# Transformer layer on eight cores: one transpose copy on another engine, a longer ring of softmax tiles, two tiles made one

## The chip, the cores and the metric

The kernel runs on the eight cores of one Trainium2 chip, the same program on every core with other data. The metric is the device time of one launch in microseconds (us), that of the slowest core. PE is the matrix engine, DVE the vector engine, ACT the scalar engine; POOL and SP issue DMAs here. Each engine takes its own instructions in program order.

## The reference

One layer on x of 8192 x 4096 (one batch), in f32: attention with 32 query heads of 128 and a single K and V head, causal, and a linear layer with a mixture of eight low-rank experts, each behind a layer norm and with the residual added.

```python
x = x + attn(layernorm(x), wq, wk, wv, wo)
x = x + ffn(layernorm(x), W_base, b_base, W_router, lora_A, lora_B)
# attn
q = (x @ wq).reshape(B, T, 32, 128); k = x @ wk; v = x @ wv
probs = softmax(causal(q k^T / sqrt(128)))
return (probs v) @ wo
# ffn: top 2 of 8 experts of rank 16
return x @ W_base.T + b_base + 2 * sum_e w_e (x A_e^T) B_e^T
```

## The kernel before, in words

A token tile is 128 tokens. Core i owns the eight tiles 8k+i (k = 0 to 7, a "slot" each) and computes queries, attention and output for them; K and V of all 64 tiles are computed by every core. The list of work is written out by hand: `Sched.event` appends to an engine's list, and each event waits for the events named in `waits`. Since an engine works its list in order, the order in which events are made is the order on the engine.

Stage one (lines 385 to 597) goes over the 64 tiles p. `stageA(p)`: SP loads the tile (2 MB) into one of three buffers `xst`, DVE computes eight `bn_stats` pieces (L461) and aggregates them (L469), ACT makes ln and exp for 1/sqrt (L476, L479), DVE makes the shift (L482). `stageB(p)`: ACT normalises the left half of the tile to bf16 (L491) and DVE the right half (L494); PE makes 32 transposes into the single PSUM tile `ptx` (L506); two copies, `em_teA` (L518) and `em_teB` (L523), move it to `xnTq`, 16 of 32 chunks each; for every eighth tile two more copies (`em_spA` on ACT, L532, `em_spB` on DVE, L537) put the core's own tile, the spare-slot copy, into `xnT`. `stageB2(p)`: PE multiplies with V's weights (32 matmuls, `vps`, L553) and at every odd p with K's for two tiles (32 matmuls of 256 columns, `kps`, L567). `stageB3(p)`: ACT copies V (L576) and at odd p K (L580) out of PSUM. The loop runs, for each p, stageA(p), stageB3(p-4), stageB2(p-2), stageB(p-1), so that V's matmuls of tile p-2 wait for a copy of V that stands on ACT behind ln and exp of tile p.

Stage two projects the first 8 heads' queries in 16 half steps of 32 matmuls (`qps`, L634). Stage three, `add_attention` (L143), goes over 64 entries (8 groups of four heads times 8 slots); before each of the first 48 one more half step of the query projection is put in. An entry of slot k has 8k+8 key tiles, taken in batches of two: two score matmuls (L242), exp on ACT (one of 1024 columns, L265; for the first eight key tiles two of 512, L260) into the ring `at_uring` of NU tiles, and two PV matmuls (L282) one to two batches later. DVE adds up the denominators per group of six tiles in bf16 (L300, L307, L308) and then into `at_sacc` in f32 (L323); ahead of the last group it masks the diagonal tile (L295), for which the last PV matmuls wait. In the next entry PE sums `at_sacc` over partitions (L186), ACT copies the sum to `at_sden` (L193), DVE takes the reciprocal (L199) into `at_sinvb` and multiplies PV's result with it (`raw`, L205). An exp waits until the ring's tile is free, that is until the DVE addition and the PV matmul of the tile NU before it are done.

Stage four is the output projection (L711) with the residual (L731), stage five the second layer norm, and then the router, the experts and the linear layer (L1009).

Of the kernel before, what the change touches and what calls it, by code (L numbers as in the profile page):

```python
# [8 lines left out]
F32 = mybir.dt.float32  # L9
# [11 lines left out]
SCALE = 1.0 / float(np.sqrt(128.0))  # L21
SHIFT = -10.0
PADBIAS = -30000.0
NU = 12
EPS = 1e-5


# [115 lines left out]
def add_attention(sched, alloc, palloc, kT, V, qT, rawT, tri01, biasv, bias10,  # L143
# [3 lines left out]
    psum_s = palloc("at_psum_s", [128, 512], F32)  # L147
    uring = alloc("at_uring", [128, NU * 512], BF16)
    sacc = [alloc(f"at_sacc{i}", [128, 512], F32) for i in range(2)]
# [1 line left out]
    tq = alloc("at_tq", [128, 512], BF16)  # L151
    tr = alloc("at_tr", [128, 512], BF16)
    sden = [alloc(f"at_sden{i}", [128, 512], F32) for i in range(2)]
    sinvb = [alloc(f"at_sinvb{i}", [128, 512], F32) for i in range(2)]

    def qslice(g, k):
        off = (k * 32 + g * GH) * 128
# [2 lines left out]
    def u_t(gj, n=1):  # L160
        s = (gj % NU) * 512
        return uring[:, s:s + n * 512]
# [3 lines left out]
    fin = {}  # L166
# [4 lines left out]
    def ev_a(emit, waits=()):  # L171
        return sched.event("scalar", emit, waits)
# [15 lines left out]

    def make_sevac(x, f):
        waits = [f["ssum"]]  # L190
        if x - 2 in fin and "recip" in fin[x - 2]:
            waits.append(fin[x - 2]["recip"])
        f["sevac"] = ev_a(lambda s, x=x: s.copy(sden[x % 2][:], psum_s[:]), waits)  # L193

    def make_recip(x, f):
# [14 lines left out]
    for ei, (g, k) in enumerate(entries):  # L210
# [8 lines left out]
        f = {}  # L219
# [29 lines left out]
        def exp_event(bi):  # L249
            j0, b = bl[bi]  # L250
            gj = gj0 + j0
            waits = [s_ev[bi]]
            if gj + b - 1 >= NU:
                waits.append(st["pair_ev_by_gj"][gj + b - 1 - NU])
                waits.append(st["pv_ev_by_gj"][gj + b - 1 - NU])

# [70 lines left out]
        for b in range(nb):  # L327
            scores_event(b)
            exp_event(b)
            if fprev:  # L330
                if b == 0:
                    make_ssum(ei - 1, fprev)
                    make_sevac(ei - 1, fprev)
                elif b == 1:
                    make_recip(ei - 1, fprev)
                elif b == 2:
                    make_raw(ei - 1, fprev, *entries[ei - 1])
            if b >= 2:
                pv_event(b - 2)
            for gi in glast.get(b, []):  # L340
                tree_group(gi)
# [9 lines left out]
    f = fin[last]  # L351
    g, k = entries[last]
    make_ssum(last, f)
    make_sevac(last, f)
    make_recip(last, f)
    make_raw(last, f, g, k)
# [3 lines left out]
def build_nc():  # L360
# [16 lines left out]
    sched = Sched()  # L377
# [5 lines left out]
    with left:  # L383
# [22 lines left out]
                             waits=[ev_setup])  # L406
        ev_oc0 = sched.event("gpsimd", lambda g: g.memset(onechunk[:], 0.0))
        ev_oc = sched.event("gpsimd", lambda g: g.memset(onechunk[0:1, :], 1.0),
                            waits=[ev_oc0])
# [5 lines left out]
        def r1(name, shape, dtype):  # L415
# [20 lines left out]
            waits=consts, inc=16, sem="c_wkv")  # L436
# [49 lines left out]
        def stageB(p):  # L486
            q4, r4 = p // 2, p % 2
            wap = [ev_nm_l[p]]
            if p >= 2:
                wap.append(ev_tx[p - 2])  # L490
            ev_apA = sched.event("scalar", lambda s, p=p: s.activation(  # L491
                xn_bf[p % 2][:, 0:2048], xst[p % 3][:, 0:2048], AF.Identity,
                bias=negmur[p % 4][:], scale=rstd[p % 4][:]), waits=wap)
            ev_apB = sched.event("vector", lambda v, p=p: v.tensor_scalar(  # L494
                xn_bf[p % 2][:, 2048:4096], xst[p % 3][:, 2048:4096],
                rstd[p % 4][:], negmur[p % 4][:], OP.mult, OP.add), waits=wap)
            ev_apply[p] = ev_apB
            ev_applyA[p] = ev_apA
            wtx = [ev_apA, ev_apB]
            if p >= 1:  # L500
                wtx.append(ev_txevac[p - 1][0])
                wtx.append(ev_txevac[p - 1][1])

            def em_tx(t, p=p):
                for c in range(NCHUNK):
                    ins = t.transpose(ptx[:, c * 128:(c + 1) * 128],  # L506
                                      xn_bf[p % 2][:, c * 128:(c + 1) * 128], ident[:])
                return ins
            ev_tx[p] = sched.event("tensor", em_tx, waits=wtx)

            wtev = [ev_tx[p]]
            if q4 >= 1:
                wtev.append(ev_kv[q4 - 1])
            if p >= 2:
                wtev.append(ev_vmm[p - 2])

            def em_teA(s, r4=r4):
                return s.copy(  # L518
                    xnTq[:].rearrange("q (c n) -> q c n", c=NCHUNK)[:, 0:16, r4 * 128:(r4 + 1) * 128],
                    ptx[:].rearrange("q (c n) -> q c n", c=NCHUNK)[:, 0:16, :])  # L520

            def em_teB(s, r4=r4):
                return s.copy(  # L523
                    xnTq[:].rearrange("q (c n) -> q c n", c=NCHUNK)[:, 16:32, r4 * 128:(r4 + 1) * 128],
                    ptx[:].rearrange("q (c n) -> q c n", c=NCHUNK)[:, 16:32, :])
            ev_teA = sched.event("scalar", em_teA, waits=wtev)
            ev_teB = sched.event("scalar", em_teB, waits=[ev_teA])
            if p % 8 == 7:
                kslot = p // 8

                def em_spA(s, kslot=kslot):
                    return s.copy(  # L532
                        xnT[:].rearrange("q (c n) -> q c n", c=NCHUNK)[:, 0:16, kslot * 128:(kslot + 1) * 128],
                        ptx[:].rearrange("q (c n) -> q c n", c=NCHUNK)[:, 0:16, :])

                def em_spB(v, kslot=kslot):
                    return v.tensor_copy(  # L537
                        xnT[:].rearrange("q (c n) -> q c n", c=NCHUNK)[:, 16:32, kslot * 128:(kslot + 1) * 128],
                        ptx[:].rearrange("q (c n) -> q c n", c=NCHUNK)[:, 16:32, :])
                ev_teA = sched.event("scalar", em_spA, waits=[ev_teA])  # L540
                ev_teB = sched.event("vector", em_spB, waits=[ev_teB])
            ev_txevac[p] = (ev_teA, ev_teB)
# [40 lines left out]
        for p in range(NPOS):  # L583
            stageA(p)
            if p >= 4:
                stageB3(p - 4)
            if p >= 2:
                stageB2(p - 2)
            if p >= 1:
                stageB(p - 1)  # L590
        stageB3(NPOS - 4)
        stageB2(NPOS - 2)
        stageB3(NPOS - 3)
        stageB(NPOS - 1)
        stageB2(NPOS - 1)
        stageB3(NPOS - 2)
# [60 lines left out]
        def qready(g):  # L657
            e = ev_qev[4 * g + 3]
            assert e is not None, f"q outtile {4 * g + 3} not yet emitted"
            return e  # L660
        add_attention(
            sched,
            lambda n, s, d: p3.enter_context(nc.sbuf_tensor(n, s, d, side="right")),
# [28 lines left out]
        for os_ in range(8):  # L692
# [3 lines left out]
            else:  # L696
# [5 lines left out]
                waits=w, inc=16, sem=f"c_wo{os_ % 2}")  # L702
            for tt in range(8):
# [15 lines left out]
                if j >= 2:  # L719
# [6 lines left out]
                    waits=w, inc=16, sem=f"c_xs{tt % 2}")  # L726
                w = [ev_ymm[(os_, tt)], ev_xs[(os_, tt)]]
                if j >= 2:
# [4 lines left out]
                    waits=w)  # L733
# [4 lines left out]
                    waits=[ev_yev[(os_, tt)]], inc=16, sem=f"c_x2w{tt % 2}")  # L738
# [12 lines left out]
        for os_ in range(2):  # L751
# [3 lines left out]
                waits=(p4_tail if os_ == 0 else []), inc=16, sem=f"c_wb{os_ % 2}")  # L755
# [3 lines left out]
                waits=[], inc=16, sem=f"c_wbb{os_ % 2}")  # L759
# [21 lines left out]
        for tt in range(8):  # L781
# [5 lines left out]
            def em_st2(v, tt=tt):  # L787
                for c in range(8):
# [5 lines left out]
                                waits=[ev_s])  # L794
# [4 lines left out]
                waits=wln)  # L799
            ev_rs2 = sched.event("scalar", lambda s, tt=tt: s.activation(  # L800
                rstd2[tt % 2][:], lnv2[tt % 2][:], AF.Exp, bias=0.0, scale=-0.5),
                waits=[ev_l])
# [110 lines left out]
        for tt in range(8):  # L913
            w = [ev_lge]
            if prev_lgx is not None:
# [4 lines left out]
                                   waits=[ev_ltr])  # L920
# [65 lines left out]
        for os_ in range(8):  # L986
            if os_ >= 2:
# [4 lines left out]
                    waits=[ev_y2[(os_ - 2, 7)]], inc=16, sem=f"c_wb{os_ % 2}")  # L992
# [3 lines left out]
                    waits=[ev_y2[(os_ - 2, 7)]], inc=16, sem=f"c_wbb{os_ % 2}")  # L996
            for tt in range(8):
# [25 lines left out]
                if j >= 2:  # L1023
# [5 lines left out]
                    waits=w, inc=16, sem=f"c_x2r{tt % 2}")  # L1029
                w = [ev_y2[(os_, tt)], ev_x2r[(os_, tt)]]  # L1030
                if j >= 2:
# [4 lines left out]
                    waits=w)  # L1036
# [4 lines left out]
                    waits=[ev_y2ev[(os_, tt)]], inc=16, sem=f"c_out{tt % 2}")  # L1041
# [98 lines left out]
```

How the kernel before makes its waits and increments, by code:

```python
    def body(self, engine, eng_obj, sems):  # L84
        assert self.final
        for e in self.ev[engine]:
            for w in e.waits:
                assert w.idx is not None
                eng_obj.wait_ge(sems[w.sem], w.idx)
            ins = e.emit(eng_obj)
            assert ins is not None, f"emit returned None on {engine}"
            ins.then_inc(sems[e.sem], e.inc)
# [979 lines left out]
                @block.sync  # L1072
                def _(s):
                    sched.body("sync", s, sems)
                    for name in sorted(totals.keys()):
                        s.wait_ge(sems[name], totals[name])
```

## Time and profile before

| what | value |
|---|---|
| time, median of 2 runs | 4502.37 us (4393.13 and 4611.61) |
| profiled execution | 4399.36 us |
| its span, slowest core (4) | 4397.7 us |
| spans of the eight cores | 4362.3 to 4397.7 us |
| busy of the span: PE, DVE, ACT | 3217.3, 1952.9, 1795.6 us (73%, 44%, 41%) |
| mean granted clock of PE, eight cores | 0.888 to 0.894 |

The span goes from the first to the last instruction of a core. The granted clock is the share of full speed (2.4 GHz) that PE was given; 0.5 is 1.2 GHz. Busy time of PE is modelled and counts waits inside its pipeline.

### The profile page before, as it was taken

How to read it: one execution, taken by the hardware profiler on the slowest of the kernel's cores; microseconds unless marked ns; L12 is line 12 of the kernel's file. 1: busy time of each engine (PE TensorE's matmuls, PEld its weight loads, DVE VectorE, ACT ScalarE, POOL GpSimd, SP SyncE). 2: the span in 40 equal slices, each digit the busy share in tenths (PEclk: the TensorE clock that was granted, in tenths of full speed). 3: DMA queues.
4: the chain of work that ended last, by engine and by line, in shares of the span. 5: the costliest groups of instructions: out<-in, count | busy, mean ns of one | idle time of the engine just before them, and what ended most of it. 6: DMA issues, size and time to landing. Idle time of an engine off the chain costs nothing.

```text
span 4397.7 us, 52911 instructions; the slowest of 8 cores (4362.3 to 4397.7 us)
## 1 busy us (share of the span) xinstructions
PE 3217.3 (73%) x16306; PEld 1511.4 (34%) x16530; DVE 1952.9 (44%) x3513; ACT 1795.6 (41%) x2024; POOL 91.7 (2%) x70
## 2 busy tenths in 40 slices
PE   3555555478777778778778777777669995169999
PEld 3555555433222222222222222222234442124444
DVE  4555555303665656646556566777600012310001
ACT  3545554403565556647457456777600001200000
POOL 0000000000000000000000000000000000000000
PEclk9888888899999999999899898888889997579999
DMA  6554545364212122121211200000077777607774
GB/s 178 169 171 156 172 154 170 86 60 41 18 10 20 10 20 20 10 20 11 20 16 14 20 1 1 1 1 1 6 129 145 143 150 165 137 22 139 137 141 105
DMA packets 259088, 328.70 MB, mean 75 GB/s; under 512 B 145920, under 2 KB 216704, under 8 KB 249472
## 3 DMA queue, kind: packets, MB, share of 16 engines
q0 software_dynamic: 211008, 106.96, 20.3%
q1 hardware_dynamic: 47808, 218.33, 15.7%
q8 instruction: 145, 2.38, 0.2%
q14 instruction: 127, 1.04, 0.1%
HBM read 398.66 MB, written 33.55 MB: 98 GB/s over the span
## 4 chain that ended last, share of the span: by engine, by line
PE 47%; DVE 26%; issue 10%; DMA 8%; ACT 7%; DVEq 1%; ACTq 0%; SPq 0%; POOL 0%; POOLq 0%
PE qps L634 12%; PE y2ps L1009 10%; DVE at_tp L300 9%; PE vps L553 5%; DMA xsst<-xkv 5%; DVE at_sacc L323 5%; PE yps L711 4%; PE at_sps L242 4%; DVE at_tq L307 3%; DVE at_tr L308 3%; PE at_ppv L282 3%; PE ptx L506 3%; PE kps L567 3%; ACT xnTq L518 3%; DVE at_sinvb L199 2%
## 5 line engine op out<-in xcount | busy, mean ns | idle before, releaser
L265 ACT ACTIVATE at_uring<-at_sps,bias 128x1024 bf16<-128x1024 f32 x896 | 945.5, 1114 | 42.7 <-DVE at_tp L300 33.0
L282 PE MATMUL at_ppv<-at_uring,Vs 128*128 128x512 bf16 x2256 | 694.7, 389 | 333.0 <-DVE at_uring L295 304.6
L242 PE MATMUL at_sps<-qT,kTs 128*128 128x512 bf16 x2253 | 687.0, 386 | 133.0 <-ACT at_uring L260 54.8
L300 DVE TENSOR_TENSOR at_tp<-at_uring 128x512 bf16<-128x512 bf16 x1152 | 489.8, 425 | 299.2 <-ACT at_uring L260 176.0
L634 PE MATMUL qps<-xnT,wqbf 128*128 128x512 bf16 x2011 | 526.1, 424 | 47.1 <-issue 32.3
L553 PE MATMUL vps<-wkvbf,xnTq 128*128 128x128 bf16 x2048 | 215.9, 300 | 371.3 <-ACT Vs L576 347.7
L711 PE MATMUL yps<-xnT,qT 128*128 128x512 bf16 x2007 | 442.8, 380 | 57.1 <-issue 48.6
L1009 PE MATMUL y2ps<-ws,xnT 128*128 128x512 bf16 x2007 | 449.8, 379 | 4.7 <-DVE h_wT L966 2.6
L199 DVE RECIPROCAL at_sinvb<-at_sden 128x512 f32<-128x512 f32 x64 | 214.6, 3353 | 522.2 <-ACT at_sden L193 522.2
L282 PEld LDWEIGHTS at_ppv<-at_uring,Vs 128*128 128x128 bf16 x2304 | 214.6, 97 | 637.3 <-issue 400.0
L242 PEld LDWEIGHTS at_sps<-qT,kTs 128*128 128x128 bf16 x2304 | 161.4, 98 | 659.8 <-issue 646.8
L645 ACT CAST qT<-qps 128x512 bf16<-128x512 f32 x64 | 37.4, 585 | 819.3 <-PE qps L634 819.3
L260 ACT ACTIVATE at_uring<-at_sps,biasvsb 128x512 bf16<-128x512 f32 x512 | 311.4, 706 | 108.7 <-PE at_sps L242 97.5
L634 PEld LDWEIGHTS qps<-xnT,wqbf 128*128 128x128 bf16 x2048 | 220.3, 108 | 357.5 <-issue 172.7
L553 PEld LDWEIGHTS vps<-wkvbf,xnTq 128*128 128x128 bf16 x2048 | 201.1, 141 | 380.6 <-issue 380.6
L461 DVE BATCH_NORM_STATS2 stats<-xst 128x6 f32<-128x512 f32 x512 | 309.8, 679 | 40.6 <-DMA xst<-xkv 40.6
L711 PEld LDWEIGHTS yps<-xnT,qT 128*128 128x128 bf16 x2048 | 200.4, 98 | 300.5 <-issue 61.4
L1009 PEld LDWEIGHTS y2ps<-ws,xnT 128*128 128x128 bf16 x2048 | 200.3, 98 | 244.4 <-issue 3.0
L518 ACT COPY xnTq<-ptx 128x2048 bf16<-128x2048 bf16 x64 | 119.4, 1865 | 354.4 <-PE ptx L506 354.4
L731 DVE TENSOR_TENSOR x2st<-yps,xsst 128x512 f32<-128x512 f32 x64 | 44.3, 692 | 451.2 <-DMA xsst<-xkv 334.2
L1034 DVE TENSOR_TENSOR x3st<-y2ps,x2r 128x512 f32<-128x512 f32 x64 | 44.3, 692 | 426.9 <-DMA x2r<-x2scr 263.5
L797 ACT ACTIVATE lnv<-mv,epst 128x1 f32<-128x1 f32 x8 | 2.4, 294 | 553.4 <-DVE mv L793 553.4
(99 smaller groups left out, 2164.0 us busy)
## 6 DMA issues: line engine op xcount, KB each, us to landing
xst<-xkv SPq DMA_DIRECT2D x64, 2048.0 KB, 10.2
wqbf<-wq POOLq DMA_DIRECT2D x32, 1024.0 KB, 13.8
xnT<-wo POOLq DMA_DIRECT2D x8, 4096.0 KB, 38.5
ws<-wbT POOLq DMA_DIRECT2D x8, 4096.0 KB, 35.7
xsst<-xkv SPq DMA_DIRECT2D x64, 256.0 KB, 4.2
x2scr<-x2st SPq DMA_DIRECT2D x64, 256.0 KB, 2.5
x2rd<-x2scr SPq DMA_DIRECT2D x8, 2048.0 KB, 13.2
x2r<-x2scr SPq DMA_DIRECT2D x64, 256.0 KB, 4.5
```

Source lines behind the costliest of these rows:

```text
L199: f["recip"] = ev_v(lambda v, x=x: v.reciprocal(sinvb[x % 2][:], sden[x % 2][:]), waits)
L242: ins = t.matmul(sps[bi % 2][:, (jj - j0) * 512:(jj - j0 + 1) * 512], kT[:, jj * 128:(jj + 1) * 128], qslice(g, k), start=True, stop=True)
L260: ins = s.activation(u_t(gj + (jj - j0)), sps[bi % 2][:, (jj - j0) * 512:(jj - j0 + 1) * 512], AF.Exp, bias=biasv[:, jj:jj + 1], scale=SCALE)
L265: ins = s.activation(u_t(gj, b), sps[bi % 2][:, 0:b * 512], AF.Exp, bias=bias10[:], scale=SCALE)
L282: ins = t.matmul(ppv[ei % 2][:], V[:, jj * 128:(jj + 1) * 128], u_t(gj0 + jj), start=(jj == 0), stop=(jj == nj - 1))
L300: e = ev_v(lambda v, pi=pi, jj=jj, gj0=gj0: v.tensor_tensor(tp[pi][:], u_t(gj0 + jj), u_t(gj0 + jj + 1), OP.add), [exp_ev[jj // 2]])
L461: ins = v.bn_stats(stats[:, c * 6:(c + 1) * 6], xst[p % 3][:, c * 512:(c + 1) * 512])
L518: return s.copy(xnTq[:].rearrange("q (c n) -> q c n", c=NCHUNK)[:, 0:16, r4 * 128:(r4 + 1) * 128], ptx[:].rearrange("q (c n) -> q c n", c= ...
L553: ins = t.matmul(vps[p % 2][:], xnTq[:, c * 256 + r4 * 128:c * 256 + (r4 + 1) * 128], wkvbf[:, c:c + 1, 128:256].rearrange('p a n -> p (a ...
L634: ins = t.matmul(qps[:], wqbf[ot % 2][:, c:c + 1, :].rearrange('p a n -> p (a n)'), xnT[:, c * 1024 + hh * 512:c * 1024 + (hh + 1) * 512], ...
L711: ins = t.matmul(yps[j % NB4][:], rawT4[:, tt, ic * 128:(ic + 1) * 128], xnT[:, (os_ % 2) * 16384 + ic * 512:(os_ % 2) * 16384 + (ic + 1) ...
L1009: t.matmul(y2ps[j % NB5][:], xn2T[:, dc * 1024 + tt * 128:dc * 1024 + (tt + 1) * 128], ws5[os_ % 2][:, dc:dc + 1, :].rearrange("p a n -> p ...
```

## The change

Three edits. The ring of U tiles, `at_uring`, has 16 tiles instead of 12. The tile `at_sinvb` goes: the reciprocal is written over `at_sden`, which takes the same room that the ring gains, and the copy into `at_sden` now waits for the product `raw` of the entry two before, where it waited for that entry's reciprocal. In stage one the second copy out of `ptx`, `em_teB`, is made by DVE instead of ACT and waits for the transposes (and the matmuls that read `xnTq` before), no longer for the first copy.

```diff
-NU = 12
+NU = 16
...
     sden = [alloc(f"at_sden{i}", [128, 512], F32) for i in range(2)]
-    sinvb = [alloc(f"at_sinvb{i}", [128, 512], F32) for i in range(2)]
+    sinvb = sden
...
         waits = [f["ssum"]]
-        if x - 2 in fin and "recip" in fin[x - 2]:
-            waits.append(fin[x - 2]["recip"])
+        if x - 2 in fin and "raw" in fin[x - 2]:
+            waits.append(fin[x - 2]["raw"])
         f["sevac"] = ev_a(lambda s, x=x: s.copy(sden[x % 2][:], psum_s[:]), waits)
...
-            def em_teB(s, r4=r4):
-                return s.copy(
+            def em_teB(v, r4=r4):
+                return v.tensor_copy(
                     xnTq[:].rearrange("q (c n) -> q c n", c=NCHUNK)[:, 16:32, r4 * 128:(r4 + 1) * 128],
                     ptx[:].rearrange("q (c n) -> q c n", c=NCHUNK)[:, 16:32, :])
             ev_teA = sched.event("scalar", em_teA, waits=wtev)
-            ev_teB = sched.event("scalar", em_teB, waits=[ev_teA])
+            ev_teB = sched.event("vector", em_teB, waits=wtev)
```

How this moves instructions in stage one, on DVE, for two tiles (+ is new; `xn_bf` is the normalised tile, `stats` the statistics of the tile after it):

```order
 L482 TENSOR_SCALAR negmur2<-mv2,rstd2 128x1 [waits sem_scalar]
 L494 TENSOR_SCALAR xn_bf1<-xst1,rstd1,negmur1 128x2048 [waits sem_vector]
+L523 COPY xnTq<-ptx 128x16x128 [waits sem_tensor]
 L461 BN_STATS stats<-xst0 128x6 [waits sem_c_x0,sem_vector]
 L461 BN_STATS stats<-xst0 128x6 x7
```

The copy that waits for PE (`sem_tensor`) now stands between the normalisation of one tile and the statistics of the next.

On ACT the same copy goes, between the first copy and the ln of the tile that follows:

```order
 L491 ACTIVATE xn_bf0<-xst2,negmur2,rstd2 128x2048
 L518 COPY xnTq<-ptx 128x16x128
-L523 COPY xnTq<-ptx 128x16x128
 L476 ACTIVATE lnv0<-mv0,epst 128x1
 L479 ACTIVATE rstd0<-lnv0 128x1
```

The ln waits for DVE's aggregation as before; the orders on PE, POOL and SP are the same as they were, in attention too.

## Rows read from the trace of the kernel before

**Rows 1.** Page, first line; then busy us (count) of PE, PEld, DVE, ACT, POOL; PEclk.
```profile
span 4397.7 us, 52911 instructions; the slowest of 8 cores (4362.3 to 4397.7 us)
...
0.00:866.00 866.00, 457.70 (x5120) 432.62 (x5120) 437.45 (x712) 427.46 (x426) 3.69 (x11) 0.84 0.50 159
1028.00:3170.00 2142.00, 1660.47 (x6114) 570.10 (x6237) 1350.59 (x2489) 1300.01 (x1519) 36.86 (x22) 0.91 0.13 12
```

**Rows 2.** Timeline, stage one: start, duration, instruction, [idle before it, releaser].
```profile
207.43 3.47 PE L553 MATMUL vps<-wkvbf,xnTq 128*128 128x128 bf16 x32 [4.80 <-ACT Vs L576]
208.68 4.84 DVE L461 BATCH_NORM_STATS2 stats<-xst 128x6 f32<-128x512 f32 x8
212.99 1.86 ACT L518 COPY xnTq<-ptx 128x2048 bf16<-128x2048 bf16 x1 [3.71 <-PE ptx L506]
213.62 0.37 DVE L469 BATCH_NORM_AGGREGATE mv<-stats 128x2 f32<-128x48 f32 x1
214.94 1.86 ACT L523 COPY xnTq<-ptx 128x2048 bf16<-128x2048 bf16 x1
...
217.59 3.40 PE L553 MATMUL vps<-wkvbf,xnTq 128*128 128x128 bf16 x32 [4.80 <-ACT Vs L576]
220.94 4.84 DVE L461 BATCH_NORM_STATS2 stats<-xst 128x6 f32<-128x512 f32 x8 [2.02 <-DMA xst<-xkv]
...
226.66 1.86 ACT L518 COPY xnTq<-ptx 128x2048 bf16<-128x2048 bf16 x1 [6.94 <-PE ptx L506]
...
231.26 0.96 PE L553 MATMUL vps<-wkvbf,xnTq 128*128 128x128 bf16 x9 [4.80 <-ACT Vs L576]
```

**Rows 3.** Timeline of PE: V's matmuls of tile 0 and of tile 61.
```profile
57.60 3.46 PE L553 MATMUL vps<-wkvbf,xnTq 128*128 128x128 bf16 x32 [19.49 <-DMA wkvbf<-wkv]
...
831.72 3.15 PE L553 MATMUL vps<-wkvbf,xnTq 128*128 128x128 bf16 x32 [4.81 <-ACT Vs L576]
```

**Rows 4.** Timeline, an iteration with the spare-slot copy.
```profile
240.74 1.23 DVE L537 COPY xnT<-ptx 128x2048 bf16<-128x2048 bf16 x1 [8.15 <-ACT xnTq L523]
241.88 4.83 DVE L461 BATCH_NORM_STATS2 stats<-xst 128x6 f32<-128x512 f32 x8
246.81 0.37 DVE L469 BATCH_NORM_AGGREGATE mv<-stats 128x2 f32<-128x48 f32 x1
...
248.22 3.57 PE L553 MATMUL vps<-wkvbf,xnTq 128*128 128x128 bf16 x32 [11.61 <-ACT Vs L576]
```

**Rows 5.** Timeline, attention, DVE and ACT.
```profile
2924.45 1.48 DVE L300 TENSOR_TENSOR at_tp<-at_uring 128x512 bf16<-128x512 bf16 x3
...
2927.89 1.49 DVE L300 TENSOR_TENSOR at_tp<-at_uring 128x512 bf16<-128x512 bf16 x3
...
2928.46 3.17 ACT L265 ACTIVATE at_uring<-at_sps,bias 128x1024 bf16<-128x1024 f32 x3 [0.27 <-DVE at_tp L300]
```

**Rows 6.** Page, DMA issues: the tile loads, KB each, median us to landing.
```profile
xst<-xkv SPq DMA_DIRECT2D x64, 2048.0 KB, 10.2
```

**Rows 7.** Windows of V's and K's matmuls, columns as in rows 1; granted clock third last.
```profile
207.40:210.60 3.20, 3.17 (x32) 3.20 (x33) 3.20 (x6) 1.88 (x1) 0.00 (x0) 0.53 0.00 0
248.20:251.60 3.40, 3.38 (x33) 3.40 (x34) 3.08 (x5) 2.14 (x2) 0.00 (x0) 0.50 0.01 2
251.60:255.20 3.60, 3.60 (x34) 3.17 (x33) 3.43 (x7) 0.00 (x0) 0.00 (x0) 0.95 0.91 278
```

**Rows 8.** Waits in attention, 1030 to 3170: total us, times, longest.
```profile
ACT at_uring L265 <- DVE at_tp L300: 33.0, 115, 0.6
...
ACT at_uring L265 <- PE at_ppv L282: 6.0, 27, 0.4
ACT at_uring L260 <- DVE at_tq L311: 5.7, 1, 5.7
ACT at_uring L260 <- DVE at_tp L300: 4.5, 1, 4.5
```

## The prediction

> **What bounds the kernel now.** I first cut the span by stages with the table of windows. Stage one (normalise, transpose, project to K and V) takes the first 866 us and stage three (attention) 2142 us, from 1028 to 3170 [rows 1]. In stage one no engine is busy much more than half: PE 457.70, DVE 437.45, ACT 427.46 of 866 us. Such a stage is set by a loop of waits, so counts of busy time cannot price a moved instruction; the loop has to be walked.
>
> The timeline of two iterations shows the loop [rows 2]. I call V the start of a tile's 32 V matmuls (vps). V 207.43; transposes right behind it on PE; at 212.99, V+5.56, ACT's first copy out of ptx; at 214.94 the second; then ln, rsqrt and the copy Vs, whose end at about V+10 lets PE start the next V at 217.59. That is 10.16 us. Every second iteration has 32 K matmuls (kps) between: the copy comes at V+9.07 (217.59 to 226.66) and the next V at 231.26, 13.67 us in all. DVE is not on this loop: its statistics start as soon as it has applied the normalisation (208.68, V+1.25), beside PE's work, and the aggregation that ACT's ln waits for starts at 213.62, some 3 us before ACT is free of its copies.
>
> Is the loop the whole stage? V of tile 0 starts at 57.60 and V of tile 61 at 831.72 [rows 3]: 61 intervals in 774.1 us. 31 short ones make 315.0 and 30 long ones 410.1. Seven of the intervals carry a spare-slot copy into xnT and are longer: from 231.26 to 248.22 [rows 2, 4], 16.96 instead of 10.16, so 6.80 more, 47.6 for seven. The sum is 772.7, 1.4 us short of the trace. Nothing else bounds the stage, the loads included.
>
> In attention I read the timeline of DVE beside ACT [rows 5]: DVE's group of six tiles starts at 2924.45 and the next at 2927.89, 3.44 us, with no wait between; ACT starts its next three double exponentials at 2928.46, after 0.27 us of waiting for DVE. So where the ring of U tiles is full, DVE is the bound and ACT's wait is its slack.
>
> **Part one: the second copy, from ACT to DVE.** It takes 64 copies off ACT. On the loop that is 1.95 us an iteration (212.99 to 214.94, the first copy; the second costs the same again up to ln). But DVE's order puts the copy between the apply and the next statistics. The copy waits for the transposes, and the transposes stand on PE behind V (and K) of the same iteration. So the next statistics, which today run beside PE, can't start before the transposes are through. Aggregation follows them, ACT's ln waits for it, and the Vs copy that releases the next V is queued on ACT behind ln and rsqrt. All of it becomes one serial loop.
>
> The trace has this loop already, at the spare-slot iterations, where a DVE copy waits for the copies of ptx today [rows 4]: DVE copy 240.74 (1.23 us), statistics 241.88, aggregation 246.81, next V 248.22, so 7.48 us from the start of a DVE copy to the next V. I take that path as the price, since it is the same instructions in the same order. The copy may start when ACT's first copy does, at V+5.56 or V+9.07. New short iteration: 5.56 + 7.48 = 13.04 us. New long iteration: 9.07 + 7.48 = 16.55. Each is 2.88 longer than today: statistics, copy and aggregation (7.48) take the place of two copies, ln and the rest (4.60).
>
> Spare-slot iterations: DVE has two copies in a row, one more of 1.14 us (240.74 to 241.88): 14.18 instead of 16.96. These seven get shorter. ACT's two copies there (2 x 1.95) end before the statistics and cost nothing.
>
> Sum over 61 intervals: 31 x 13.04 = 404.2, 30 x 16.55 = 496.5, 7 x 1.14 = 8.0, together 908.7, against 774.1: **+134.6**. In the last two intervals no statistics are left, and there the move does what it says, 2 x 1.95: -3.9. Before V 0 the kernel waits for the K/V weights, and no term changes. Stage one: **+130.7 us**.
>
> Loads: a load lands 10.2 us after issue in the median [rows 6], and DVE waited for one only now and then (2.02 us at 220.94 [rows 2]). A load can be issued when the applies have freed its buffer (DVE's ends at 208.68, V+1.25), and its use at 220.94 is 12.3 us behind that. In the new loop the use comes at V+6.7 or V+10.2 of the next iteration, so 13.04 - 1.25 + 6.7 = 18.5 us or more behind it. No load is late any more; there is nothing to gain by it, as the 1.4 us above show. DMA issues themselves don't change in number or order. The granted clock of PE could react to the longer pause in each iteration: after a pause of 4.8 us V's matmuls run at 0.53, after 11.6 us at 0.50 with K's at 0.95 behind them [rows 7]. The new pause, some 7.7 us, lies between. I take 0; the rival below prices the other end.
>
> **Part two: ring of 16 for 12.** ACT may run eight double tiles ahead of DVE instead of six. The waits for DVE and PE that can be the ring's are 33.0 and 6.0 us in sum, and two of 5.7 and 4.5 us stand in the same table [rows 8]. Upper bound of the gain 49.2 us. But DVE doesn't wait while ACT does [rows 5], and the last mask, for which PE's last PV matmuls wait, stands in DVE's queue behind every group. ACT done earlier makes PE wait longer for the same mask. I take 0, because the row of 3.44 us a group with no idle is the nearest. Against me, longer pauses of PE could cost clock: V took 3.40 us after the short pause and 3.57 after the long one, and 64 entries at that 0.17 us are 11 us.
>
> **Part three: sinvb is sden, and the copy to sden waits for the product of two entries ago.** The product was issued on DVE a whole entry before, ahead of the sums that the denominator matmul itself waits for. The wait is met already: 0. The reciprocal now writes the tile that it reads, as many elements as before. No row shows it so; I take 0 and allow 5 us either way, which is a judgement and not a measured bound.
>
> The profiled execution took 4399.36 us with a span of 4397.7 [rows 1]. 4399.4 + 130.7 = **4530 us**, 3.0% more. The two runs shown are 4393.13 and 4611.61, so their median, 4502.37, lies 103 us above the execution that I reckon from; a median of the changed kernel may carry such a distance too, which I keep in the upper end.
>
> **The rivals.**
> *A, the copy really leaves the loop.* If statistics were not held back by the copy, each of 61 intervals would lose 1.95 us, and the last two as well: 63 x 1.95 = 123 us, 4276 us. The point from which it decides: DVE's aggregation must still start before ACT's copy ends. For it speaks that ACT's two copies stand in a row on the loop [rows 2]. Against it, the spare-slot iteration, where a DVE copy did hold the statistics back [rows 4]. Chance 0.05. The Trainium skill, TensorEngine Tiling (Array Packing), section PSUM Bottleneck, advises to use both ScalarE and VectorE for PSUM evacuation; by that rule the time would come out as in this rival, and the trace agrees with it only for the copy itself, not for what is queued behind it.
>
> *B, the ring gives back its waits.* All 49.2 us return while stage one goes as forecast: 4530 - 49 = 4481, 1.8% over. For it: ACT waits 115 times. Against it: DVE's groups stand back to back. Chance 0.09. The Trainium skill, Perfetto Trace Analysis, section Optimization Strategy, reads a gap that repeats through a stretch as a sign of too few buffers; the repeated 0.27 us fits, but the rule speaks of the engine that should be saturated, and here this is DVE, which has no gap.
>
> *C, the pause costs the clock.* If K's matmuls and the transposes ran at V's clock too: between V's 3.40 us and the copy at V+9.07 lie 5.67 us for K and transposes; the short loop has 5.56 - 3.47 = 2.09 for transposes, so 3.58 for K. At V's pace K's 256 columns would take 7, the transposes 3.5: 30 x 3.4 + 61 x 1.4 = 187 us, 4717. Against it, the clock behind the 11.6 us pause [rows 7]. Chance 0.04.
>
> *D, the change does less than it says*, DVE's copy being so late or early that the loop stays as it is: 4399, with no row for it. Chance 0.02.
>
> **How the numbers follow.** The forecast has 0.80. Range: the lower end is B, 4480; the upper end takes 11 + 5 us of unknown costs and most of the 103 us between the profiled execution and the median shown, 4640. The bound of what can be told from no change is 2%, that is 4487 here. Forecast and C are slower; B at 4481 and D are within; A is faster: 0.05 faster, 0.11 same, 0.84 slower.
>
> **What would show it.** Right: V to V of 13.0 and 16.5 us, V of tile 61 near 966 instead of 831.72, ACT's ln waiting for DVE's aggregation in nearly all iterations, statistics starting some 1.2 us after the transposes' end, and stage one ending near 997. Attention's length stays 2142 us within 15, with ACT's 33.0 us wait for at_tp gone or nearly so and PE's wait for the mask grown by about as much. Wrong: statistics that start at V+1.25 as now (A), attention shorter by tens of us (B), a granted clock under 0.9 in K's matmuls (C).

## The result and the profile after

The changed kernel is slower: 1.0374 times the time of before, 95% interval 1.0332 to 1.0416. The profiled execution took 4592.97 us, where that of before took 4399.36. Forecast were 1.030 and 4530 us. All ratios compare executions in which no half of the chip (cores 0 to 3, 4 to 7) was slower than the other at a lower granted clock; runs 7 and 8 below have too few of them and are read from single cores.

Where the time came from is a subtraction of stages. The rows below are those that answer to [rows 1] and [rows 3], on the slowest core (7): first the windows of the loop of stage one and of attention (columns as in [rows 1]), then from the timeline of PE the V matmuls of tile 0 and tile 61.

```profile
span 4591.3 us, 53255 instructions; the slowest of 8 cores (4506.6 to 4591.3 us)
```

```profile
50.67:998.49 947.82, 469.39 (x4864) 437.50 (x4865) 487.41 (x739) 294.37 (x340) 0.00 (x0) 0.70 0.43 133
1250.00:3377.00 2127.00, 1661.64 (x6160) 563.30 (x6160) 1345.65 (x2477) 1271.84 (x1497) 35.20 (x21) 0.90 0.12 11
```

```profile
50.67 3.57 PE L553 MATMUL vps<-wkvbf,xnTq 128*128 128x128 bf16 x32 [12.99 <-DMA wkvbf<-wkv]
...
998.49 3.55 PE L553 MATMUL vps<-wkvbf,xnTq 128*128 128x128 bf16 x32 [7.73 <-ACT Vs L576]
```

V of tile 0 to V of tile 61 takes 947.8 us, 173.7 more than the 774.1 of before. For attention the first and last product `raw` (L205) are the marks; before on core 4 they start at 1049.1 and 3180.3, after at 1245.4 and 3377.0:

```profile
L205 DVE TENSOR_TENSOR qT<-at_ppv,at_sinvb x64: 692/692/692, 1049.1 to 3180.3; 128x512 bf16<-128x512 f32 x64
```

```profile
L205 DVE TENSOR_TENSOR qT<-at_ppv,at_sden x64: 691/692/693, 1245.4 to 3377.0; 128x512 bf16<-128x512 f32 x64
```

2131.2 and 2131.6 us: attention didn't move. The span's 193.6 us more are -6.9 before tile 0, +173.7 in the loop, +29.5 from V of tile 61 to the first raw (217.4 before, 246.9 after), +0.4 in attention and -3.1 behind it.

Two iterations of the loop, timeline of the changed kernel, to be read beside [rows 2]:

```profile
203.27 3.52 PE L553 MATMUL vps<-wkvbf,xnTq 128*128 128x128 bf16 x32 [7.73 <-ACT Vs L576]
206.62 2.27 PE L506 MATMUL ptx<-identsb,xn_bf 128*128 128x128 bf16 x32
209.09 1.86 ACT L518 COPY xnTq<-ptx 128x2048 bf16<-128x2048 bf16 x1 [3.97 <-PE ptx L506]
209.13 1.22 DVE L523 COPY xnTq<-ptx 128x2048 bf16<-128x2048 bf16 x1 [4.53 <-PE ptx L506]
210.27 4.83 DVE L461 BATCH_NORM_STATS2 stats<-xst 128x6 f32<-128x512 f32 x8
215.21 0.37 DVE L469 BATCH_NORM_AGGREGATE mv<-stats 128x2 f32<-128x48 f32 x1
215.73 0.29 ACT L476 ACTIVATE lnv<-mv,epst 128x1 f32<-128x1 f32 x1 [4.77 <-DVE mv L469]
...
216.89 3.53 PE L553 MATMUL vps<-wkvbf,xnTq 128*128 128x128 bf16 x32 [8.00 <-ACT Vs L576]
...
220.24 4.38 PE L567 MATMUL kps<-xnTq,wkvbf 128*128 128x256 bf16 x32
224.44 2.27 PE L506 MATMUL ptx<-identsb,xn_bf 128*128 128x128 bf16 x32
...
226.97 1.23 DVE L523 COPY xnTq<-ptx 128x2048 bf16<-128x2048 bf16 x1 [9.02 <-PE ptx L506]
...
234.45 3.34 PE L553 MATMUL vps<-wkvbf,xnTq 128*128 128x128 bf16 x32 [7.73 <-ACT Vs L576]
```

The serial loop is all there. The copy of 1.22 us starts with ACT's; statistics, aggregation, ln follow without a gap, each the releaser of the next; ln waits 4.77 us for DVE, where before it waited for ACT's own copies. From the start of DVE's copy at 226.97 to the next V are 7.48 us, the number taken from the spare-slot iteration [rows 4]; the median of all iterations is 7.49. What is longer than forecast is the piece ahead of it, PE's: 10.08 us from V to the copy (216.89 to 226.97) instead of 9.07. These are the windows of V's, K's matmuls and the transposes in it (granted clock third last; [rows 7] had 0.95 for K):

```profile
217.00:220.20 3.20, 3.20 (x32) 3.20 (x31) 0.95 (x1) 2.00 (x2) 0.00 (x0) 0.50 0.21 49
220.30:224.40 4.10, 4.10 (x34) 3.40 (x32) 0.00 (x0) 0.00 (x0) 0.00 (x0) 0.81 0.93 292
224.50:226.80 2.30, 2.22 (x33) 2.02 (x31) 0.00 (x0) 0.00 (x0) 0.00 (x0) 0.81 0.91 285
```

The 0.81 is not the answer to the pause. Core 2 of the same execution has the same pause of 8.00 us and no 0.81 behind it. First its timeline, then its windows of K's matmuls and the transposes, and the window of nearly the whole loop on core 2 and on core 7:

```profile
210.79 3.57 PE L553 MATMUL vps<-wkvbf,xnTq 128*128 128x128 bf16 x32 [8.00 <-ACT Vs L576]
214.15 4.05 PE L567 MATMUL kps<-xnTq,wkvbf 128*128 128x256 bf16 x32
218.04 1.95 PE L506 MATMUL ptx<-identsb,xn_bf 128*128 128x128 bf16 x32
...
220.23 1.22 DVE L523 COPY xnTq<-ptx 128x2048 bf16<-128x2048 bf16 x1 [8.39 <-PE ptx L506]
```

```profile
214.40:217.90 3.50, 3.50 (x31) 3.04 (x30) 0.00 (x0) 0.00 (x0) 0.00 (x0) 0.92 0.90 356
218.10:219.90 1.80, 1.80 (x33) 1.72 (x31) 0.00 (x0) 0.00 (x0) 0.00 (x0) 1.00 0.75 319
```

```profile
60.00:975.00 915.00, 440.70 (x4779) 416.25 (x4776) 481.28 (x729) 291.86 (x335) 0.00 (x0) 0.76 0.36 136
60.00:975.00 915.00, 454.43 (x4697) 423.08 (x4696) 470.22 (x712) 285.34 (x329) 0.00 (x0) 0.69 0.44 135
```

In the loop the granted clock stood at 0.81 for 302 us on cores 6 and 7, 318 on cores 0 and 1, 265 on cores 4 and 5 and never on cores 2 and 3, in stretches of mostly some 160 us. V of tile 0 to V of tile 61 took 947.6 and 947.8, 950.0 and 951.1, 940.4 and 939.6, and 927.5 and 930.0 us there. Cores 2 and 3 show what the change itself costs, 19 to 21 us more than the 908.7 forecast; the 18 to 20 us more of core 7 go with the 0.81. What brings it on no run here shows.

In attention the waits answer to [rows 8]. After:

```profile
DVE at_sden L199 <- ACT at_sden L193: 522.2, 64, 11.4
PE at_ppv L282 <- DVE at_uring L295: 369.8, 64, 8.4
...
ACT at_uring L265 <- PE at_ppv L282: 3.7, 19, 0.2
```

ACT's wait for at_tp, 33.0 us before, is 0. PE waits longer for the mask instead, 369.8 us where the page of the kernel before has 304.6. The first row is a wait that the ring of 16 left as it was (522.2 on the page of before): once an entry DVE waits for the sum of the denominators, some 8 us, and in the first 48 entries that sum stands on PE behind a half step of the query projection. On cores 0 and 1, where the clock stood at 0.81 for 410 us of attention, attention took 2145.7 and 2148.3 us; on the other six 2130.8 to 2131.6.

### The profile page after: what moved, and what is told of

Same layout as the page of the kernel before. It is cut to its first block, busy times and chain, and to the rows that moved or that the text cites. A ratio compares the mean times of both kernels' runs of the same rounds, so it can differ in the third digit from the quotient of the medians.

```text
span 4591.3 us, 53255 instructions; the slowest of 8 cores (4506.6 to 4591.3 us)
## 1 busy us (share of the span) xinstructions
PE 3288.8 (72%) x16530; PEld 1542.8 (34%) x16530; DVE 2029.0 (44%) x3577; ACT 1668.9 (36%) x1960; POOL 91.7 (2%) x70
## 4 chain that ended last, share of the span: by engine, by line
PE 45%; DVE 30%; DMA 9%; issue 8%; ACT 5%; DVEq 1%; SPq 0%; ACTq 0%; POOL 0%; POOLq 0%
PE qps L634 11%; PE y2ps L1009 10%; DVE at_tp L300 8%; DVE stats L461 6%; PE vps L553 5%; DMA xsst<-xkv 5%; PE yps L711 4%; DVE at_sacc L323 4%; PE at_sps L242 4%; PE at_ppv L282 3%; PE kps L567 3%; PE ptx L506 3%; DVE at_tq L307 3%; DVE at_tr L308 3%; DMA wqbf<-wq 2%
## 5 line engine op out<-in xcount | busy, mean ns | idle before, releaser
L282 PE MATMUL at_ppv<-at_uring,Vs 128*128 128x512 bf16 x2304 | 709.1, 390 | 371.2 <-DVE at_uring L295 369.8
L265 ACT ACTIVATE at_uring<-at_sps,bias 128x1024 bf16<-128x1024 f32 x896 | 931.8, 1114 | 4.2 <-PE at_ppv L282 3.7
L242 PE MATMUL at_sps<-qT,kTs 128*128 128x512 bf16 x2304 | 698.5, 386 | 81.5 <-ACT at_uring L260 51.1
L634 PE MATMUL qps<-xnT,wqbf 128*128 128x512 bf16 x2048 | 536.7, 428 | 65.4 <-DMA wqbf<-wq 55.1
L199 DVE RECIPROCAL at_sden<-at_sden 128x512 f32<-128x512 f32 x64 | 214.6, 3353 | 522.2 <-ACT at_sden L193 522.2
L553 PEld LDWEIGHTS vps<-wkvbf,xnTq 128*128 128x128 bf16 x2048 | 210.9, 143 | 508.3 <-issue 508.3
L523 DVE COPY xnTq<-ptx 128x2048 bf16<-128x2048 bf16 x64 | 78.4, 1225 | 424.6 <-PE ptx L506 424.6
```

The lines of the kernel that those rows point to most:

```text
L199: f["recip"] = ev_v(lambda v, x=x: v.reciprocal(sinvb[x % 2][:], sden[x % 2][:]), waits)
L242: ins = t.matmul(sps[bi % 2][:, (jj - j0) * 512:(jj - j0 + 1) * 512], kT[:, jj * 128:(jj + 1) * 128], qslice(g, k), start=True, stop=True)
L265: ins = s.activation(u_t(gj, b), sps[bi % 2][:, 0:b * 512], AF.Exp, bias=bias10[:], scale=SCALE)
L282: ins = t.matmul(ppv[ei % 2][:], V[:, jj * 128:(jj + 1) * 128], u_t(gj0 + jj), start=(jj == 0), stop=(jj == nj - 1))
L553: ins = t.matmul(vps[p % 2][:], xnTq[:, c * 256 + r4 * 128:c * 256 + (r4 + 1) * 128], wkvbf[:, c:c + 1, 128:256].rearrange('p a n -> p (a ...
L634: ins = t.matmul(qps[:], wqbf[ot % 2][:, c:c + 1, :].rearrange('p a n -> p (a n)'), xnT[:, c * 1024 + hh * 512:c * 1024 + (hh + 1) * 512], ...
```

## The experiments

The reader will find each kernel as a difference from the changed kernel or the one before. "V0 to V61" is V of tile 0 to V of tile 61 on the profiled core.

**1. The copy alone.** The kernel before with this edit (and `v.tensor_copy` in `em_teB`):

```diff
-            ev_teB = sched.event("scalar", em_teB, waits=[ev_teA])
+            ev_teB = sched.event("vector", em_teB, waits=wtev)
```

> The kernel before with one edit: the second copy out of ptx is made by DVE. Ring of 12 and a tile of its own for the reciprocal stay. Theory (the serial loop of stage one makes the whole loss): as slow as the changed kernel, ratio to before 1.037 within 0.005, V of tile 0 to V of tile 61 about 930 to 945 us instead of 774, granted clock in stage one about 0.70 to 0.76. Rival (ring or shared tile carry a part of the loss, through pauses of PE and the clock): ratio 1.030 or less, attention shorter than in the changed kernel.

Measured: ratio 1.0354 (1.0298 to 1.0411), V0 to V61 931.0 us (49.60 to 980.58), attention 2131.8. On the eight cores V0 to V61 is 928 to 936 us, with at most 74 us at 0.81: the length of cores 2 and 3 of the changed kernel. Within the intervals the copy's move makes the whole loss.

**2. The ring and the shared tile alone.** The changed kernel with `em_teB` back on ACT:

```diff
-            ev_teB = sched.event("vector", em_teB, waits=wtev)
+            ev_teB = sched.event("scalar", em_teB, waits=[ev_teA])
```

> The changed kernel with the second copy out of ptx back on ACT, so the ring of 16 and the shared tile alone. Theory (DVE bounds attention, ACT's waits for the ring are slack): ratio to before 1.000 within 0.003, attention 2131 us from the first raw to the last, as in both kernels, ACT's waits for at_tp (33 us) gone. Rival (the ring's waits are on the path): ratio 0.989, attention shorter by up to 49 us.

Measured: ratio 0.9992 (0.9959 to 1.0024), attention 2132.6 us (1063.2 to 3195.8). Its waits in attention:

```profile
PE at_ppv L282 <- DVE at_uring L295: 342.7, 60, 8.4
...
ACT at_uring L265 <- DVE at_tp L300: 0.4, 2, 0.2
```

33.0 us of waits went and not one came back as time; on core 0, with the 64 waits of both kernels, PE's wait for the mask grew from 320.8 to 369.1. Within the intervals runs 1 and 2 add up to the changed kernel, so the reasons can be looked for in stage one alone.

**3. The same copy on DVE, behind the statistics.** The changed kernel with DVE's list in another order:

```diff
         for p in range(NPOS):
             stageA(p)
+            if p >= 2:
+                ev_late[p - 2]()
+            stageA2(p)
             if p >= 4:
                 stageB3(p - 4)
```

Here `stageA` ends with the aggregation, `stageA2` holds ln, exp and the shift, and `ev_late[p - 2]` makes the events of `em_teB` (and `em_spB`) of tile p-2, which `stageB` no longer makes.

> The changed kernel with one change of order on DVE: the copy out of ptx stands behind the statistics and aggregation of the next tile instead of ahead of them. Theory (not the copy's engine but its place in DVE's queue makes the loss): the statistics run beside PE again, V to V 8.2 us in short and 11.7 us in long iterations if nothing else ends last, in all 150 us less than before in stage one, ratio 0.965; if the loads (10.2 us to landing, one needed per 9.9 us) come late, between 0.965 and 0.985. Rival 1 (DVE's copy itself or the clock is what costs): ratio over 1.01. Rival 2 (the loads bound the stage): V to V about 12 us, ratio 0.995 to 1.005, DVE waiting for loads in most iterations.

Measured: ratio 0.9562 (0.9503 to 0.962), V0 to V61 609.9 us; the median of short intervals is 8.01 us, of long ones 11.70. Timeline:

```profile
219.22 1.95 PE L560 MATMUL vps<-wkvbf,xnTq 128*128 128x128 bf16 x32 [2.85 <-ACT Vs L583]
220.47 4.83 DVE L462 BATCH_NORM_STATS2 stats<-xst 128x6 f32<-128x512 f32 x8
221.53 1.95 PE L509 MATMUL ptx<-identsb,xn_bf 128*128 128x128 bf16 x32 [0.37 <-issue]
223.68 1.87 ACT L521 COPY xnTq<-ptx 128x2048 bf16<-128x2048 bf16 x1 [2.62 <-PE ptx L509]
225.40 0.37 DVE L470 BATCH_NORM_AGGREGATE mv<-stats 128x2 f32<-128x48 f32 x1
225.69 1.17 DVE L526 COPY xnTq<-ptx 128x2048 bf16<-128x2048 bf16 x1
...
227.22 2.90 PE L560 MATMUL vps<-wkvbf,xnTq 128*128 128x128 bf16 x32 [3.74 <-DVE negmur L485]
```

The statistics start at V+1.25 beside PE's matmuls, and the very same copy, 1.17 us on the same engine, now gains: 338 us less loop than in the changed kernel's core 7 and 318 less than in its core 2, by the order alone. V at 219.22 takes 1.95 us instead of 3.4, behind a pause of 2.85 us. Over the loop PE stood at half clock for 147 us, in the kernel before for 256. The loop is 164 us shorter than before (150 expected), and the span another 20, in the way to attention and behind attention; so the ratio is better than the 0.965 expected. DVE waited 29.2 us in sum for late loads on this core, 23.7 to 47.7 over the eight.

**4. The V and K copies ahead of ln on ACT.** The changed kernel with

```diff
+            if p >= 4:
+                stageB3(p - 4)
             stageA(p)
-            if p >= 4:
-                stageB3(p - 4)
```

> The changed kernel with one change of order on ACT: the copies of V and K out of PSUM stand ahead of ln and exp of the next tile instead of behind them. Theory (the loop closes through three links in a row: DVE's copy, statistics, and the V copy queued behind ln and exp; opening the last lets V's and K's matmuls run beside the statistics): V to V 11.3 us in short and about 12 us in long iterations, now bound by DVE (copy, statistics, aggregation, ln, exp, shift, apply, transposes), ratio 0.985 to 0.995. Rival (the loop is closed by DVE's order alone and doesn't pass through ACT's V copy): ratio 1.03 to 1.04, as the changed kernel.

Measured: ratio 1.0025 (0.9983 to 1.0068), V0 to V61 786.3 us; long intervals 11.96 in the median as expected, short ones 13.51 instead of 11.3. The loop does close through ACT's V copy: opened there, it gives back 161 us against core 7 (141 against core 2). But the transposes now wait for the apply, and this pause costs clock in the short iterations:

```profile
208.37 3.33 PE L506 MATMUL ptx<-identsb,xn_bf 128*128 128x128 bf16 x32 [3.88 <-ACT xn_bf L491]
...
221.98 1.95 PE L506 MATMUL ptx<-identsb,xn_bf 128*128 128x128 bf16 x32 [0.68 <-ACT xn_bf L491]
```

The same 32 transposes take 3.33 us behind a pause of 3.88 us and 1.95 behind one of 0.68. The ratio expected (0.985 to 0.995) was missed, and these 1.4 us are the larger part of the 2.2 us by which short intervals are longer than expected.

**5. Both orders at once.** Edits 3 and 4 together.

> Both changes of order at once: DVE's copy behind the statistics of the next tile, and ACT's copies of V and K ahead of ln and exp of the next tile. Theory: short iterations stay at 8.0 us, where DVE's own work (statistics, aggregation, copy, shift, apply, 8.1 us) is what they last; long ones lose up to 0.6 us of the 11.7, since ln and exp leave PE's loop. Stage one 10 to 30 us shorter than with the first order alone, ratio to before 0.950 to 0.956. Rival (loads are the bound by now): no gain, ratio 0.956 to 0.962, DVE waiting longer for loads.

Measured: ratio 0.9579 (0.955 to 0.9608), V0 to V61 606.4. No gain over run 3, so the 10 to 30 us expected didn't come: long intervals fell to 11.40 in the median, short ones grew to 8.50. The rival's ratio came true but not its reason: DVE's waits for loads were 18.5 to 48.0 us over the eight cores, in run 3 23.7 to 47.7. What ends last in these intervals was not separated.

**6. PE kept busy in its pause.** The changed kernel with

```diff
+            def em_fill(t, q4=q4):
+                for _ in range(48):
+                    ins = t.matmul(kps[q4 % 2][:, 256:512], ident[:], tri01[:, 0:256],
+                                   start=True, stop=True)
+                return ins
+            sched.event("tensor", em_fill)
```

and `kps` widened from 256 to 512 columns, to hold what nobody reads.

> The changed kernel with 48 matmuls of 256 columns behind each tile's transposes, into a part of a PSUM bank that nobody reads; they fill some 5 us of PE's pause and compute nothing. Theory (the part of the loss beyond the forecast's 130 us is granted clock, and V's matmuls run at half clock because of the pause): V's 32 matmuls take 2.0 to 2.3 us instead of 3.4, stage one from V of tile 0 to V of tile 61 840 to 890 us instead of 931 to 948, ratio 1.012 to 1.026. Rival (the clock is lowered by the load on the chip, so that more matmuls lower it further): K's matmuls and the transposes at 0.8 or less, V as slow as before, ratio 1.035 or more.

Measured: ratio 1.0228 (1.0202 to 1.0253), V0 to V61 896.6 us, granted clock in stage one 0.90 instead of 0.70. No core had 0.81 in the loop, and all eight took 895.2 to 897.8 us. So the fair match is cores 2 and 3 of the changed kernel (0.76): 48 matmuls more an iteration, and the loop is 31 to 33 us shorter. Two V's of it:

```profile
223.37 2.42 PE L560 MATMUL vps<-wkvbf,xnTq 128*128 128x128 bf16 x32 [2.49 <-ACT Vs L583]
...
236.84 1.95 PE L560 MATMUL vps<-wkvbf,xnTq 128*128 128x128 bf16 x32 [2.84 <-ACT Vs L583]
```

V's matmuls took 2.85 us in the median, which is more than the 2.0 to 2.3 expected and less than the 3.57 of the changed kernel, and the loop ended above the 840 to 890 us expected. The 19 to 21 us beyond the forecast on the cores without 0.81 are clock that the pause costs: filling it gives back more than that. The rival, that more matmuls lower the clock further, falls for this run.

**7. The same filler in the kernel of run 3**, 16 matmuls.

> The kernel with the statistics ahead of DVE's copy, and 16 matmuls of 256 columns (1.7 us) that compute nothing behind each tile's transposes. Theory: V's matmuls run at full clock in all iterations, long iterations 10.2 us instead of 11.7, short ones stay at 8.0 (DVE's work), stage one some 35 us shorter, ratio 0.948. Rival (a fuller PE is granted 0.81): V 2.3, K 4.4, transposes 2.3 us, long iterations as long as without, ratio 0.956 or above.

Measured on cores 0 to 3: spans 4177.2 to 4208.1 us, in run 3 4181.2 to 4211.9. On core 0 V0 to V61 is 595.3 us beside 603.3; over the four cores it is 3 to 12 us shorter, not the 35 expected. The granted clock of the loop did rise, on core 0 from 0.89 to 0.94, but the median long interval stayed at 11.65 (11.68 in run 3), where 10.2 was expected. So the expectation that PE bounds long iterations was wrong. Loads don't explain it: on core 0 DVE waited 46.5 us for them, in run 3 45.2.

**8. A ring of 8**, in the kernel of run 2:

```diff
-NU = 16
+NU = 8
```

> The ring and the shared tile alone (stage one as before), with a ring of 8 tiles instead of 16. Theory (DVE bounds attention; the ring only decides whether ACT or nobody waits): attention 2131 us within 10, ratio 1.000 to 1.004, ACT's waits for at_tp above 100 us. Rival (a ring of 8 is shorter than what DVE has in hand while it makes the reciprocal): DVE waits for exp after each reciprocal, attention 60 us longer or more, ratio over 1.01.

Measured on core 0: attention 2110.6 us (1047.1 to 3157.7), that is 21 us shorter than with 12 or 16, and outside the 2131 within 10 that was expected. ACT waited 145.5 us for at_tp, as expected. So a ring shorter than 12 does change the time, and it was run again with this one change.

**9. The kernel before with a ring of 8**, one number changed:

```diff
-NU = 12
+NU = 8
```

> The kernel before with a ring of 8 tiles instead of 12 and nothing else. In the trace of the ring of 8 with the shared tile attention went from 1047 to 3158 us (core 0, first raw to last), 2111 us, where both larger rings have 2131, and its granted clock was 0.94 instead of 0.90. Theory (a short ring holds ACT and PE back beside DVE, so that PE's pause before the mask shrinks from 319 us to some 190 in sum and it goes into the query projection at full clock): attention 2111 us within 5, ratio 0.995. Rival (the 20 us were of that one run): attention 2131, ratio 1.000.

Measured: ratio 0.9953 (0.9937 to 0.997), attention 2109.8 us (1049.4 to 3159.2). Window of attention and three waits:

```profile
1050.00:3150.00 2100.00, 1642.46 (x6168) 561.08 (x6166) 1343.42 (x2480) 1301.16 (x1500) 35.20 (x21) 0.94 0.13 12
```

```profile
DVE at_sinvb L199 <- ACT at_sden L193: 500.4, 64, 11.3
PE at_ppv L282 <- DVE at_uring L295: 196.7, 64, 5.7
...
ACT at_uring L265 <- DVE at_tp L300: 145.4, 246, 2.1
```

**10. The kernel of run 3 with a ring of 8.**

> The statistics ahead of DVE's copy in stage one, and a ring of 8 in attention: the two edits that gained, together. Theory (they act in different stages and add up): stage one from V of tile 0 to V of tile 61 603 to 610 us, attention 2111 us, ratio 0.951 (0.956 less 0.005). Rival (the clock gained in one stage is taken back in the other): ratio 0.956 or above.

Measured: ratio 0.9525 (0.9508 to 0.9542), 4190.02 us in the profiled execution, V0 to V61 608.1, attention 2105.9 (873.5 to 2979.4). This version beats both kernels, and within the intervals its gains are those of runs 3 and 9 added.

## Why the prediction was right, and where it was off

*The serial loop of part one* was right in mechanism and in its price. Rows show 7.48 us from DVE's copy to the next V; run 3 shows that it is the copy's place in the queue and not the engine, and run 4 that the loop closes where the prediction said, through the V copy behind ln and exp.

*The clock, "I take 0",* is the term that was mis-sized. Forecast for the 61 intervals were 908.7 us, measured 947.8 on core 7. The 39.1 us are missing in the pieces from V to the copy: they sum to 485.9 us where 31 x 5.56 + 30 x 9.07 make 444.5, and the pieces from the copy to the next V sum to 462.0 instead of 464.3. Half of it, 19 to 21 us, is on every core and is the pause's. V's matmuls run at 0.50 instead of 0.53 and are 0.17 us longer, 61 times. The transposes right behind V in short iterations take 0.2 us longer, 31 times. K's matmuls are 0.1 us longer, 30 times, and DVE's copy starts 0.04 us behind ACT's. The first of these stood in the prediction's own rows: it took 3.57 instead of 3.40 us for V behind a long pause and counted 64 times 0.17 us for attention, but nothing for the 61 intervals of stage one, whose pause it had just made longer. The other half goes with the 0.81, which no row of the kernel before had in this stage, so the prediction could not know of it. Rival C gave a granted clock under 0.9 in K's matmuls as its sign. Core 7 showed it with 0.81 and cores 2 and 3 did not, and the 0.5 that its 187 us go by came on no core.

*The way to attention*, forecast as -3.9 us, was +29.5 on the slowest core. From V of tile 61 to that of tile 63 it gave 2.6 of the 3.9 us (22.55 instead of 25.13), then PE waited for the query weights:

```profile
PE qps L634 <- DMA wqbf<-wq: 55.1, 5, 36.1
```

Such a wait stood on cores 7, 6 and 0 (55.1, 54.4, 27.9 us) and not on 2 and 4, where the way was 4.7 and 6.6 us shorter than on the same cores before. The kernel before has it too, 14 to 23 us on five cores and none on cores 2, 4 and 7. Why these loads land late on some cores was not tried and stays open. The 63 us between the forecast 4530 and the measured 4593 are thus +39.1 in the loop, +33.4 on this way (29.5 where -3.9 was forecast), +0.4 in attention, -3.1 behind it and -6.9 at the start.

*The start* was 6.9 us earlier, since V of tile 0 waits for the K/V weights and these landed sooner (57.60 before, 50.67 after). The prediction said that no term changes there. It belongs to the order on DVE: V of tile 0 starts at 49 to 52 us on all cores of the runs with the copy ahead of the statistics (1, 4, 6) and at 56 to 59 us in the others.

*Ring and shared tile at 0*: right, run 2. The reason given, that DVE's groups stand back to back, holds inside an entry. Between entries DVE waits for the denominators (on core 0 523.0 us in all before, 522.7 in run 2), and a longer ring does not shorten that wait. So the prediction's "DVE is the bound" is not the whole of attention; the ring of 8 is faster through this very wait (run 9). The 11 us allowed for PE's longer pauses were not needed between 12 and 16. *Loads no longer late*: right, DVE's waits for them behind the first went from 23.2 to 1.9 us, and nothing was gained by it. *Rival A* was the copy leaving the loop. It falls for this change; run 3 shows that it would have needed DVE's statistics ahead of the copy. By the Trainium skill, TensorEngine Tiling (Array Packing), section PSUM Bottleneck, both engines should share the copies out of PSUM. Runs 1 and 3 are the two sides of that advice, 1.035 and 0.956 with the same copy on the same engine. *Rival B* falls by run 2.

## What to carry to other kernels

Before an instruction is moved to a less busy engine, write down what stands behind it in that engine's queue and who waits for that: here a copy of 1.2 us that waited for PE pushed 5 us of statistics from beside PE's work onto its path. Put the moved instruction behind the work that others wait for and that is ready earlier, and the same move gains. A place in the trace where the new order already occurs gives the price to a hundredth of a microsecond (7.48 forecast, 7.49 in the median), but only for the piece itself; what the longer pause does to the matmuls behind it must be priced for every iteration. And before a low granted clock is put down to a change, look at the other cores of the same execution.

## What the runs showed of the hardware that was not expected

A shorter ring made attention faster. On core 0 of run 9 ACT waits 143.0 us for DVE instead of 32.4, and attention is 2110.7 us instead of 2131.7. PE's waits for the mask sum to 187.8 us instead of 320.8, and the granted clock is 0.94 instead of 0.90. All of the 21 us are won in DVE's wait for the denominators; core 0 before and in run 9:

```profile
DVE at_sinvb L199 <- ACT at_sden L193: 523.0, 64, 11.4
DVE at_sinvb L199 <- ACT at_sden L193: 501.1, 64, 11.3
```

And they fall to the entries with a half step of the query projection behind the mask: the first 47 intervals from `raw` to `raw` sum to 1652.1 us instead of 1672.8, the last 16 to 458.6 instead of 458.9. The 46 half steps between the first and last `raw` sum to 385.7 us instead of 402.3, and six of them took less than 7.5 us, where none did before. Behind a pause of 2.71 us such a half step took 8.76 us, behind one of 1.01 us 7.07 (run 9):

```profile
1896.37 0.59 PE L282 MATMUL at_ppv<-at_uring,Vs 128*128 128x512 bf16 x2 [2.71 <-DVE at_uring L295]
1896.80 8.76 PE L634 MATMUL qps<-xnT,wqbf 128*128 128x512 bf16 x32
...
1923.76 0.59 PE L282 MATMUL at_ppv<-at_uring,Vs 128*128 128x512 bf16 x2 [1.01 <-DVE at_uring L295]
1924.19 7.07 PE L634 MATMUL qps<-xnT,wqbf 128*128 128x512 bf16 x32
```

That the clock is the cause is read from such rows and was not tried by itself, and some 4 of the 21 us are not in the half steps. More time at half clock is not in itself more time of the stage: on core 0 PE stood at half clock for 454 us of attention with the ring of 16 (run 2) and for 406 with 12, and both took 2131.7 us.

The second thing is the granted 0.81. It came in pairs of cores (0 and 1, 2 and 3, 4 and 5, 6 and 7) and mostly in stretches of some 160 us. In the changed kernel cores 2 and 3 had none in the loop while cores 0 and 1 had 318 us of it. In run 1 cores 4 to 7 had none, with the same pauses. In run 6, with PE busy for 82% of the loop's window on core 6 instead of 50%, no core had any. It went with some 18 us more of loop on core 7 and 14 to 17 us of attention on cores 0 and 1. Neither the pause nor the number of matmuls alone explains it, and what does stays open.
